# Splitting the projected features in joined instructions, with ScalarE's casts moved ahead of its wait and of the signs

**Profiler page.** The page is one execution under the profiler, slowest core; times in us unless marked ns, Lnnn a source line. Parts: engine busy times, 40 slices in busy tenths (PEclk is TensorE's granted clock), DMA queues, the critical chain, the costliest instruction groups (busy, mean ns, idle before and its releaser), DMA issues.

```text
span 1307.0 us, 47772 instructions
## 1 busy us (share of the span) xinstructions
PE 1132.2 (87%) x20810; PEld 1101.1 (84%) x20810; DVE 1208.2 (92%) x2207; ACT 1117.3 (85%) x1348; POOL 329.4 (25%) x520
## 2 busy tenths in 40 slices
PE   2629999899899899998999753999999999999997
PEld 1529999899889898998998643999999989989996
DVE  7599989989899898998999979989999999999997
ACT  2286999989989799898997657999999999999995
POOL 4245555545444355444451000000000000000000
PEclk9959999999999899999999996999999999999999
DMA  9999999999999999999998110010101010000001
GB/s 170 212 208 170 210 216 210 209 216 209 214 210 208 216 209 215 206 208 215 208 204 168 25 43 1 3 27 3 35 3 34 10 28 12 25 26 12 18 3 26
DMA packets 125818, 158.29 MB, mean 121 GB/s; under 512 B 57888, under 2 KB 58016, under 8 KB 125600
## 3 DMA queue, kind: packets, MB, share of 16 engines
q0 software_dynamic: 73728, 134.25, 55.4%
q1 hardware_dynamic: 51872, 20.85, 7.0%
HBM read 284.98 MB, written 4.26 MB: 221 GB/s over the span
## 4 chain that ended last, share of the span: by engine, by line
PE 34%; DVE 29%; DMA 18%; issue 8%; ACT 3%; POOL 0%; DVEq 0%; ACTq 0%; SPq 0%
PE psum L1379 31%; DMA stream<-in_adj_dram 18%; DVE toggle L1020 6%; DVE work L1025 6%; DVE work L989 5%; DVE stream L759 4%; DVE toggle L1002 2%; ACT stream L621 2%; PE psum L1274 1%; ACT toggle L604 1%; PE psum L1359 1%; PE psum L1296 1%; DVE parts_d L866 1%; POOL stream L701 0%; DVE work L856 0%
## 5 line engine op out<-in xcount | busy, mean ns | idle before, releaser
L604 ACT ACTIVATE toggle<-s_row,steep_d 128x1024 uint8<-128x1024 f32 x907 | 963.6, 1163 | 72.2 <-PE psum L1379 70.7
L1379 PE MATMUL psum<-parts_d,toggle 128*128 128x130 f16 x8192 | 971.5, 222 | 47.1 <-DVE work L1025 46.4
L1379 PE MATMUL psum<-parts_g,work 128*128 128x130 f16 x8192 | 970.9, 221 | 0.4 <-issue 0.3
L1379 PEld LDWEIGHTS psum<-parts_d,toggle 128*128 128x128 fp8e4 x8192 | 797.7, 98 | 54.6 <-DVE work L1025 48.3
L1379 PEld LDWEIGHTS psum<-parts_g,work 128*128 128x128 fp8e4 x8192 | 805.5, 98 | 6.8 <-issue 1.9
L701 POOL DMA_DIRECT2D stream<-in_adj_dram x512 | 328.0, 657 | 350.3 <-PE psum L1274 330.5
L1020 DVE TENSOR_TENSOR toggle<-work,toggle 128x1024 int32<-128x1024 int32 x256 | 311.6, 1217 | 15.4 <-ACT toggle L604 12.8
L1025 DVE TENSOR_TENSOR work<-work,toggle 128x1024 int32<-128x1024 int32 x256 | 311.2, 1216 | 0.8
L759 DVE TENSOR_SCALAR stream<-stream 128x1024 bf16<-128x1024 bf16 x512 | 208.9, 423 | 36.8 <-DMA stream<-in_adj_dram 35.6
L989 DVE TENSOR_SCALAR work<-words 128x512 uint16<-128x512 uint16 (+2 forms) x640 | 198.4, 366 | 1.0 <-PE psum L1379 0.8
L1274 PE MATMUL psum<-pack_w,stream 128*128 128x8 bf16 x4096 | 128.0, 166 | 48.1 <-DVE stream L759 48.0
(11 more groups left out here) (140 smaller groups left out, 315.1 us busy)
## 6 DMA issues: line engine op xcount, KB each, us to landing
stream<-in_adj_dram POOLq DMA_DIRECT2D x512, 256.0 KB, 15.6
s_row<-s_scratch SPq DMA_DIRECT2D x16, 512.0 KB, 5.5
stream<-x_scratch SPq DMA_DIRECT2D x9, 256.0 KB, 4.1
toggle<-in_x_dram SPq DMA_DIRECT2D x4, 512.0 KB, 6.9
x_tile<-in_x_dram SPq DMA_DIRECT2D x8, 256.0 KB, 17.6
x_scratch<-y_tile SPq DMA_DIRECT2D x8, 256.0 KB, 15.4
out_dram<-stream SPq DMA_DIRECT2D x7, 256.0 KB, 2.6
stream<-x_scratch SPq DMA_DIRECT2D x3, 512.0 KB, 14.9
```

Of the source, the lines that this page charges most:

```text
L604: ins = nc.scalar.activation(tog[L][:, c % TOG, j, :], row, ACT.Relu, scale=STEEP, bias=steep_d[:, t:t + 1])
L1379: ins = nc.tensor.matmul(psum[:, bank, COLS[third]:COLS[third + 1]], mask.bitcast(FP8), parts[e][:, t, :, :].rearrange("p k h -> p (k h)") ...
```

**Old kernel.**

| | before |
|---|---|
| median of 3 runs | 1312.31 us (1310.55 to 1312.84) |
| the profiled execution's own time | 1308.83 us |
| its span | 1307.0 us |
| PE busy | 1132.2 us (87%) |
| DVE busy | 1208.2 us (92%) |
| ACT busy | 1117.3 us (85%) |
| POOL busy | 329.4 us (25%) |
| chain that ended last | PE 34%; DVE 29%; DMA 18%; issue 8%; ACT 3% |
| mean granted TensorE clock | 0.958 |

**Reference program.**

```python
def layer(x, adj, W, a):                       # layer 1 uses W.T
    h = relu(layernorm(x))
    Wh = h @ W                                 # 8192 x 64
    e = leaky_relu((Wh @ a1)[:, None] + (Wh @ a2)[None, :], 0.2)
    attention = softmax(where(adj > 0, e, -9e15), axis=1)
    return x + elu(attention @ Wh)
x = layer(x, adj, L0_gnn_W, L0_gnn_a)
x = layer(x, adj, L1_gnn_W, L1_gnn_a)
```

**Modification.** VectorE scales and subtracts `d` and `g` in one instruction of 1,024 columns, where it took two of 512, and ScalarE casts both in one; the two buffers of parts become one, and each pair of semaphores one. A step of `plant` stands ahead of the wait for each cast from the second split on, and one behind the subtraction. ScalarE's wait for the s rows moves from before the first cast to after the casts of the second split, and the signs of chunk i-1 come after the casts of split i, so that the signs of chunk 3 are made in `group`.

```diff
--- before.py
+++ after.py
@@ -141,8 +141,8 @@
 
 
         words = sb("words", [P, TILES, N // BITS], U16)
-        parts = (sb("parts_d", [P, TILES, PARTS, H], FP16),
-                 sb("parts_g", [P, TILES, PARTS, H], FP16))
+        both_parts = sb("parts", [P, 2, TILES, PARTS, H], FP16)
+        parts = [both_parts[:, e] for e in range(2)]
         work = sb("work", [P, UNPACKED * CPU * BLOCK], U8)
         toggle = sb("toggle", [P, TOG * BLOCK], U8)
         stream = sb("stream", [P, RING, LW], BF16)
@@ -284,9 +284,9 @@
         whmean_mm = sem("whmean_mm")
         seed_step = sem("seed_step")
         seed_ready = sem("seed_ready")
-        scaled = [sem("scaled_dve"), sem("scaled_pool")]
-        hi_ready = [sem("hi_dve"), sem("hi_pool")]
-        parts_ready = [sem("parts_dve"), sem("parts_pool")]
+        scaled = sem("scaled")
+        hi_ready = sem("hi_ready")
+        parts_ready = sem("parts_ready")
         stage_in = [sem(f"stage_in{s}") for s in range(RING)]
         conv = sem("conv")
         packed = sem("packed")
@@ -560,20 +560,20 @@
 
                 def round_off(i):
                     for k in range(2):
-                        for e in range(2):
-                            act.wait_ge(scaled[e], i * 2 + (L * SPLITS + k + 1))
-                            settled(act)
-                            nc.scalar.copy(parts[e][:, bass.ds((i * 2 + k) * SB, SB), 0, 0:F],
-                                           rest[:, e, k, :, :]).then_inc(hi_ready[e], 1)
+                        act.wait_ge(scaled, i * 2 + (L * SPLITS + k + 1))
+                        nc.scalar.copy(both_parts[:, :, (i * 2 + k) * SB:(i * 2 + k + 1) * SB, 0, 0:F],
+                                       rest[:, :, k, :, :]).then_inc(hi_ready, 1)
 
                 if L == 0:
                     store_words(2)
-                act.wait_ge(row_in, rows_landed(L, 0))
                 for i in range(SPLITS // 2):
                     round_off(i)
                     if L == 0 and i > 0:
                         store_words(i + 2)
-                    signs(L, 0, i)
+                    if i == 1:
+                        act.wait_ge(row_in, rows_landed(L, 0))
+                    if i > 0:
+                        signs(L, 0, i - 1)
 
             def general(L):
                 act.wait_ge(gen_d_turn[L], 1)
@@ -633,7 +633,7 @@
                 if not first:
                     act.wait_ge(row_in, rows_landed(L, g))
                 for c in range(CHUNKS[L]):
-                    if not (first and c < SPLITS // 2):
+                    if not (first and c < SPLITS // 2 - 1):
                         signs(L, g, c)
                     if L == 0:
                         for k in words_at(chunk(0, g, c)):
@@ -715,8 +715,7 @@
         @block.vector
         def _(dve):
             dve.sem_inc(wh_free, 2)
-            dve.sem_inc(parts_ready[0], 2)
-            dve.sem_inc(parts_ready[1], 2)
+            dve.sem_inc(parts_ready, 2)
             dve.sem_inc(sums_free, 1)
             links = [0]
 
@@ -848,31 +847,31 @@
                     nc.vector.tensor_tensor(parts[e][:, :, 1, F], dg[:, e, :], parts[e][:, :, 0, F], ALU.subtract)
 
                 def split(i):
-                    for e in range(2):
-                        dve.wait_ge(parts_ready[e], i * 2 + (L * SPLITS + 2))
+                    dve.wait_ge(parts_ready, i * 2 + (L * SPLITS + 2))
                     for k in range(2):
-                        t = bass.ds((i * 2 + k) * SB, SB)
-                        for e in range(2):
-                            nc.vector.tensor_tensor(rest[:, e, k, :, :], whs[L][:, t, :],
-                                                    dg[:, e, t].unsqueeze(2).to_broadcast((P, SB, F)),
-                                                    ALU.mult).then_inc(scaled[e], 1)
+                        t = slice((i * 2 + k) * SB, (i * 2 + k + 1) * SB)
+                        nc.vector.tensor_tensor(rest[:, :, k, :, :],
+                                                whs[L][:, t, :].unsqueeze(1).to_broadcast((P, 2, SB, F)),
+                                                dg[:, :, t].unsqueeze(3).to_broadcast((P, 2, SB, F)),
+                                                ALU.mult).then_inc(scaled, 1)
                     if L == 0:
                         for s in range(24 + 6 * i, 30 + 6 * i):
                             convert(s)
                     for k in range(2):
-                        t = bass.ds((i * 2 + k) * SB, SB)
-                        for e in range(2):
-                            dve.wait_ge(hi_ready[e], i * 2 + (L * SPLITS + k + 1))
-                            nc.vector.tensor_tensor(parts[e][:, t, 1, 0:F], rest[:, e, k, :, :], parts[e][:, t, 0, 0:F],
-                                                    ALU.subtract).then_inc(parts_ready[e], 1)
-                            if i > 0 and i * 4 + k * 2 + e - 4 < 9:
-                                plant(L, i * 4 + k * 2 + e - 4)
+                        t = slice((i * 2 + k) * SB, (i * 2 + k + 1) * SB)
+                        n = 4 * (i - 1) + 2 * k
+                        if 0 <= n < 9:
+                            plant(L, n)
+                        dve.wait_ge(hi_ready, i * 2 + (L * SPLITS + k + 1))
+                        nc.vector.tensor_tensor(both_parts[:, :, t, 1, 0:F], rest[:, :, k, :, :], both_parts[:, :, t, 0, 0:F],
+                                                ALU.subtract).then_inc(parts_ready, 1)
+                        if 0 <= n + 1 < 9:
+                            plant(L, n + 1)
 
                 for i in range(SPLITS // 2):
                     split(i)
 
-                dve.wait_ge(parts_ready[1], (L + 1) * SPLITS + 2)
-                dve.wait_ge(parts_ready[0], (L + 1) * SPLITS + 2)
+                dve.wait_ge(parts_ready, (L + 1) * SPLITS + 2)
 
             def plant(L, n):
 
@@ -1392,8 +1391,7 @@
             for L in range(2):
                 if L == 1:
                     prepare(1)
-                for e in range(2):
-                    pe.wait_ge(parts_ready[e], (L + 1) * SPLITS + 2)
+                pe.wait_ge(parts_ready, (L + 1) * SPLITS + 2)
                 pe.wait_ge(seed_ready, L + 1)
                 if L == 0:
                     for g in range(LGROUPS[0]):
```

**Forecast.** VectorE was taken to bound both layers' stretches from exponentials to first masks, with TensorE waiting. 1312.3 us less 2.1 (layer 1) and 2.4 (layer 0) gave 1307.8 us, between 1305.3 and 1310.8.

**Effect.** The kernel needs nearly the same time, 0.31% less.

| | before | after |
|---|---|---|
| median, 13 runs each | 1312.04 us (1310.11 to 1317.71) | 1308.09 us (1304.60 to 1314.80) |
| ratio of after to before | | 0.9969, 95% interval 0.9958 to 0.9981 |
| the profiled execution's own time | 1308.83 us | 1310.08 us |
| its span | 1307.0 us | 1308.3 us |
| mean granted clock | 0.958 | 0.954 |

The ratio is worth 4.1 us (2.5 to 5.5). The two profiled executions stand the other way round: that of before is 3.2 us under its kernel's median, that of after 2.0 us over it. They can be compared stretch by stretch, not by their spans.

The account below looks back on a forecast made before the run.

Parts of the forecast that it names:

- VectorE bounds the stretch, and time there reaches the end: Between exponentials and first masks VectorE has hardly a gap while TensorE waits; in layer 1 every microsecond saved moves the end.
- Joining saves 0.06 us an instruction, 1.0 us a layer: VectorE's 1,024-column instruction: 1.14 us from start to start against 1.20 for a pair, on 16 joined instructions a layer.
- The waits for casts: 1.4 us saved in layer 0: VectorE's 1.4 us of idle time before layer 0's subtractions goes entirely; with joining the stretch shortens by 2.4 us.
- The waits for casts: 1.2 of 2.3 us kept in layer 1: Of VectorE's 2.3 us idle before layer 1's subtractions, 1.2 stays and 1.1 is saved; the stretch shortens by 2.1 us.
- Layer 0's gain is passed on whole by the adjacency stream: An earlier first mask brings stream requests forward, so layer 0's 2.4 us counts whole; if not passed on, 1310.2 us.
- Slower by 7.7 us if a joined instruction costs two separate ones: Strongest way to slower: 32 joined instructions take 1.38 us, costing 0.24 us each, leaving 1315.5 us; chance of slower 0.06.

**Why the prediction was right, and which of its terms was too small.**

The measured change is 4.1 us (2.5 to 5.5), from a ratio of 0.9969 (0.9958 to 0.9981); 4.5 us were forecast. Its main cause is that VectorE reaches the first mask of each layer earlier: from its first product on it took 34.51 us before and 32.08 us after in layer 0, and 24.60 us and 21.93 us in layer 1, together 5.1 us. TensorE's products of a layer wait for that mask. The greater part comes from ScalarE's order: with it alone the two stretches were 1.10 and 2.34 us shorter, with the joining alone 0.73 and 0.96 us.

- **VectorE bounds the stretch, and time there reaches the end.** Right, in both layers. Added to the changed kernel, sixteen reductions made the stretch 18.1 us longer in layer 0 or 17.1 us in layer 1, one kernel for each. Against the kernel before, whose stretches are 5.1 us longer in sum, that should cost 13.0 us and 12.0 us; 15.0 us (11.3 to 18.5) and 11.6 us (7.9 to 15.2) were measured.
- **Joining saves 0.06 us an instruction, 1.0 us a layer.** Right in size: with the joining alone the stretches were 0.73 and 0.96 us shorter and the kernel 2.2 us faster (0.1 to 4.5). In layer 0 VectorE's wait for the first, longer cast, which was still late there, grew from 1.4 to 1.6 us. The instruction of 1,024 columns takes 1.22 us, forecast as 1.23. The Trainium skill, in "VectorE: DVE Perf Modes", section "The TRN2 errata", gives an fp32 tensor_tensor as (N + 151) / 0.96 ns. By that rule an estimate is 1.224 us at 1,024 columns and 0.691 us at 512; the trace agrees, with 1.22 and 0.69 us.
- **The waits for casts: 1.4 us saved in layer 0.** Right: VectorE doesn't wait for a cast there any more, and 1.4 and 1.0 us are the 2.43 us by which the stretch shrank. With the order changed alone the wait was gone too, but the stretch shrank by 1.10 us; the trace has a new gap of 0.3 us there that nothing is seen to end.
- **The waits for casts: 1.2 of 2.3 us kept in layer 1.** This is the term that was mis-sized. 0.7 us were left, so 1.6 us were saved where 1.1 us were forecast, and layer 1's stretch shrank by 2.67 us, not by 2.1. The casts of 1,024 columns take 1.04 us, but the small steps that plant the seed now stand in front of the wait and fill part of it. In the two rounds that still wait, the changed kernel's timeline has these steps start at 787.71 and 793.55 us and the subtractions at 788.24 and 794.29 us, 0.53 and 0.74 us later: 1.3 us, of which the steps fill all but 0.7. With nothing in front of the waits VectorE would idle for about those 1.3 us, which is an estimate from these starts and near the 1.2 us forecast. No run has the joined casts without the moved steps. With ScalarE's order changed alone, and pairs of 512 columns, only 0.2 us of wait was left and the stretch was 2.34 us shorter: the order is what saves the waits, and the joined casts give 0.5 us of it back.
- **Layer 0's gain is passed on whole by the adjacency stream.** Right, as far as the runs resolve it: with the split longer by 18.1 us the part from the first mask to layer 1's first product took 680.84 us, against 679.15 us in the changed kernel and 678.56 before, so there is no sign that the ring of the stream took up any of the delay. With the change in layer 0 alone the kernel was 3.0 us faster (0.5 to 5.5). The stream ran at 180 GB/s instead of 167 from 101 to 131 us, in part at a higher granted clock (0.98 against 0.95); with layer 0 alone changed, at 0.95, it was 173 GB/s.
- **Slower by 7.7 us if a joined instruction costs two separate ones.** It doesn't: 1.22 us, not 1.38.

The pair of profiled executions alone would have misled: after its first mask in layer 1 the changed kernel took 511.61 us where that of before took 505.97. A kernel with the same code of layer 1, and only layer 0 as before, took 505.73 us there, and one with the whole change and a longer split in layer 1 took 505.56. What differs is the granted clock, as the last section shows. Over all runs the change doesn't lower it: the mean granted clock was 0.957 in the 13 runs after and 0.956 in 35 runs of before. That the stretches' 5.1 us show as 4.1 us lies inside the interval, and no run separates the two. So the closeness of 4.5 us forecast to 4.1 us measured is in part luck: the sum had the stretches 0.6 us too short.

**What to carry to other kernels.**

Two engines that hand small tiles to and fro cost the waiting engine every wait of its partner's that stands in front of the hand-over, so put the partner's long and independent work (here four signs of 4.26 us together) and its waits for others behind the hand-over, one round late. Joining two instructions saves only their fixed part, here 0.06 us of 1.2, and makes the hand-over coarser; where the partner is already late, small independent steps in front of the wait take up the difference. For a change of 0.3% read the length of the stretch it acts on from the trace, since single executions of this kernel differ by more.

**What the runs showed of the hardware.**

Behind the first mask of layer 1, the same code took 505.6 to 511.6 us in different executions. At the start of a group of rows TensorE waits about 3 us for ScalarE to empty the accumulators. In some groups the granted clock then falls to its lower level, 1.2 GHz (about 0.5 in the rows), and comes back to 2.4 GHz after some microseconds of steady products. One such fall in the kernel with the change in layer 1 alone, in short windows:

```profile
923.00:926.00 3.00, 1.93 (x34) 1.75 (x31) 3.00 (x4) 3.00 (x8) 0.00 (x0) 1.00 0.28 75
926.00:929.00 3.00, 0.98 (x14) 0.85 (x15) 3.00 (x6) 3.00 (x12) 0.00 (x0) 1.00 0.75 201
929.00:932.00 3.00, 3.00 (x29) 2.65 (x27) 2.97 (x5) 3.00 (x4) 0.00 (x0) 0.52 0.00 0
932.00:935.00 3.00, 3.00 (x49) 2.93 (x48) 2.13 (x3) 1.48 (x2) 0.00 (x0) 0.91 0.00 0
935.00:938.00 3.00, 3.00 (x57) 3.00 (x55) 2.39 (x6) 2.69 (x3) 0.00 (x0) 1.00 0.02 5
```

While the clock is 0.52 TensorE does 29 products in 3 us, and 57 at 1.00. A window of 25 us with one fall has a mean clock of 0.93, so it loses 0.07 of 25 us, an estimated 1.75 us. Between the first 25 us and the last 37 us the kernel after had falls worth four such units in its profiled execution and that of before one, a difference of 5.3 us; in the first 25 us its clock was 0.82 against 0.88, 1.5 us more. The parts behind the first mask of layer 1 differ by 5.6 us in all. Each kernel's runs spread over 5 to 11 us. The same group start without a fall, in the kernel with the joining alone, where TensorE was idle for 2.9 us of the window:

```profile
921.00:946.00 25.00, 22.07 (x380) 21.56 (x378) 24.10 (x34) 23.53 (x35) 0.00 (x0) 1.00 0.17 46
```

The Trainium skill, in "TensorE: Matmul & The Clock Gate", section "Part 1: The HAM clock gate", says that the default state is throttled and that activity releases it. The short windows agree: 1.9 and 1.0 us of products in two windows of 3 us, then 0.52, then 1.00 after steady work. Why the clock falls at one group's start and not at another with nearly the same pause was not tried.
